# Two layer joins merged into one program per engine, key loads split in four, first queries loaded a stage earlier

**Profile.** The page is one execution under the profiler, slowest core; times in us unless marked ns, Lnnn a source line. Parts: engine busy times, 40 slices in busy tenths (PEclk is TensorE's granted clock), DMA queues, the critical chain, the costliest instruction groups (busy, mean ns, idle before and its releaser), DMA issues. The chain is left out here.

```text
span 2637.2 us, 51130 instructions
## 1 busy us (share of the span) xinstructions
PE 2113.7 (80%) x20792; PEld 1377.3 (52%) x20792; DVE 1414.5 (54%) x2978; ACT 1016.3 (39%) x1954; POOL 862.2 (33%) x1440
## 2 busy tenths in 40 slices
PE   6888879997763477878875377788887699999997
PEld 4666645554432344555454244554466466666664
DVE  5777643324854567656734566657735434334332
ACT  2222211111325456667844456667852121221120
POOL 2444411113541765532450666423452200000000
PEclk9999989998985566776685566765687799999999
DMA  3000000003295100000054110010004000000000
GB/s 123 2 1 2 1 0 1 0 0 109 80 159 61 14 15 13 14 14 14 7 72 47 14 14 14 14 14 2 2 3 147 0 9 9 8 0 8 8 8 16
DMA packets 92569, 68.59 MB, mean 26 GB/s; under 512 B 56547, under 2 KB 83683, under 8 KB 92227
## 3 DMA queue, kind: packets, MB, share of 16 engines
q1 hardware_dynamic: 88800, 59.08, 10.9%
q10 hardware_dynamic: 3555, 6.49, 1.7%
HBM read 43.99 MB, written 20.97 MB: 25 GB/s over the span
## 5 line engine op out<-in xcount | busy, mean ns | idle before, releaser
L1311 ACT ACTIVATE att_ps_s<-att_ps_s,att_neg_max 128x256 f32<-128x256 f32 (+7 forms) x512 | 365.8, 721 | 248.5 <-DVE att_neg_max L1182 248.0
L1380 PE MATMUL att_ps_s<-k_all,att_q_blk 96*128 96x512 bf16 (+3 forms) x768 | 299.5, 490 | 110.7 <-ACT att_ps_s L1311 89.4
L1182 DVE TENSOR_REDUCE att_neg_max<-att_ps_s 128x1 f32<-128x640 f32 (+7 forms) x352 | 346.1, 1026 | 58.0 <-PE att_ps_s L1383 55.7
L1168 POOL TENSOR_TENSOR att_outer<-att_leaf,att_inverse 128x31 f32<-128x31 f32 (+15 forms) x496 | 251.9, 508 | 278.4 <-DVE att_leaf L1219 240.8
L1172 POOL TENSOR_TENSOR att_inverse<-att_inverse,att_outer 128x31 f32<-128x31 f32 (+15 forms) x496 | 268.6, 542 | 38.9
L1828 PE MATMUL moe_ps_y<-moe_w,moe_hT 128*128 128x256 f32 x1152 | 262.1, 381 | 3.1 <-DVE moe_hT L1715 3.1
L1812 PE MATMUL moe_ps_h<-moe_xT,moe_w 128*128 128x512 f32 x576 | 261.7, 598 | 0.0
L1726 DVE SCALAR_TENSOR_TENSOR moe_acc<-moe_ps_y,moe_comb,moe_acc 128x256 f32<-128x256 f32 x256 | 106.2, 477 | 288.4 <-PE moe_ps_y L1828 288.4
L1828 PEld LDWEIGHTS moe_ps_y<-moe_w,moe_hT 128*128 128x128 f32 x1152 | 219.3, 191 | 64.7 <-issue 32.5
L1336 ACT ACTIVATE att_probs<-att_ps_s 128x1024 f32<-128x1024 f32 x168 | 170.7, 1026 | 146.0 <-PE att_ps_p L1421 87.7
L1770 ACT ACTIVATE moe_hT<-moe_ps_h 128x512 f32<-128x512 f32 x128 | 69.5, 594 | 354.1 <-PE moe_ps_h L1812 288.6
(11 more groups left out here) (214 smaller groups left out, 3546.4 us busy)
## 6 DMA issues: line engine op xcount, KB each, us to landing
qk_parts<-rot_stage SPq DMA_DIRECT2D x8, 1536.0 KB, 5.9
att_q_blk<-qk_parts SPq DMA_DIRECT2D x192, 64.0 KB, 4.0
k_all<-qk_parts ACTq DMA_DIRECT2D x24, 256.0 KB, 23.3
k_all<-qk_parts SPq DMA_DIRECT2D x24, 256.0 KB, 11.3
x_rest<-x_sb SPq DMA_DIRECT2D x1, 4096.0 KB, 18.5
x_sb<-x_rest SPq DMA_DIRECT2D x8, 512.0 KB, 4.4
moe_w<-in_L_ffn_w SPq DMA_DIRECT2D x16, 256.0 KB, 5.7
out_x<-x_sb SPq DMA_DIRECT2D x8, 512.0 KB, 2.9
```

The lines of the kernel that those rows point to most:

```text
L1168: pool.tensor_tensor(t, leaf[:, k + 1:LEAF, k].unsqueeze(2).broadcast_to([P, below, w]), inverse[:, k, 0:w].unsqueeze(1).broadcast_to([P, ...
L1182: dve.tensor_reduce(neg_max[:, t.p % 2, t.a:t.a + n], room(t).rearrange("p (n w) -> p n w", n=n)[:, :, 0:W], AX, ALU.max, negate=True).the ...
L1311: last = act.activation(out, out, ACT.Exp, bias=neg_max[:, t.p % 2, h:h + 1], accum_out=total[:, t.p % 2, h:h + 1])
L1380: mm = pe.matmul(out[:, c:c + w], q_blk[0:KROWS, p % 3, h, :], k_all[0:KROWS, h, c:c + w], start=True, stop=not own)
```

**Timings so far.**

- median of three runs: 2648.28 us (2639.0 to 2648.73)
- profiled execution: 2639.01 us, span 2637.2 us
- TensorE matmul busy: 2113.7 us (80%)
- VectorE busy: 1414.5 us (54%)
- ScalarE busy: 1016.3 us (39%)
- GpSimd busy: 862.2 us (33%)
- granted TensorE clock, mean: 0.812

**Reference program.**

```python
x = x + ln(linear_attention(ln(x), Wq, Wk, Wv, Wo, bo))   # 16 heads of 16, elu + 1 features, causal prefix sums
x = x + ln(silu(ln(x) @ wg.T) * (ln(x) @ wu.T) @ wd.T)     # 768 hidden, int32 weights times 1/127
x = x + ln(attention(ln(x), Wqkv, bqkv, Wd, bd))           # causal softmax; A solves (I - tril(P, -1)) A = diag(P) V
x = x + ln(experts(ln(x)))                                 # 8 experts, top 2 of a softmax router, and a gated shared one
```

**Modification.** Linear attention and the gated FFN become one block, and so do the output projection and the experts: each engine goes from one to the other without a rendezvous. VectorE casts the FFN's weights, and measures and normalises its first group, inside the last eight tiles of linear attention. It measures and normalises the experts' first group inside the projection's last four groups. PSUM banks are shared between the halves, and waits guard the handover. In the rotary stage the 24 key loads are issued six at a time in groups 3 to 6, and in the last group ScalarE also issues the 12 loads of the first queries, into a tile that outlives the stage.

```diff
 # rotary_projection, ScalarE
-                    if g == GROUPS // 2 + 1:
-                        for c in range(4):
-                            load_keys(act, k_all, k_source(parts), 0, c, k_loaded[c])
+                    if GROUPS // 2 - 1 <= g < GROUPS - 1:
+                        c = g - GROUPS // 2 + 1
+                        load_keys(act, k_all, k_source(parts), 0, c, k_loaded[c])
+                    if last:
+                        load_queries(act, q_first, k_source(parts), 0, q_loaded[0])
...
 # softmax_and_solve, SyncE
-                for p in range(3):
-                    load_q(p)
+                for p in range(1, 3):
+                    load_queries(sp, q_blk[p % 3], src, p, q_loaded[p])
...
 # linear_attention_and_ffn, VectorE, end of step s of the tile loop
+                    if s == TILES - 3:
+                        dve.wait_ge(m["x_added"], GT)
+                        inputs(0)
+                    if s == TILES - 1:
+                        ffn_norm(0)
+                    if TILES - 8 <= s < TILES - 5:
+                        cast(s - TILES + 8)
+                run_steps(dve, GROUPS, ffn_step)
...
 # GpSimd, start of step s of its tile loop
+                    if s == TILES - 2:
+                        norm_power(ln_in, pool, 0)
...
 # ScalarE, after its tile loop
+                f_turned(0, 0)
+                run_steps(act, GROUPS, ffn_step)
...
 # TensorE, after its tile loop
+                pe.wait_ge(m["masked"], 2 * TILES)
                 turn(0)
-                pe.wait_ge(m["w_cast"], 3)
-                run_steps(pe, GROUPS, step)
+                pe.wait_ge(fm["w_cast"], 3)
+                pe.wait_ge(m["qk_taken"], TILES)
+                pe.wait_ge(m["state_masked"], TILES)
+                pe.wait_ge(m["y_biased"], TILES)
+                run_steps(pe, GROUPS, ffn_step)
...
 # VectorE's FFN step, first group only: before it measures group 1
+                        if c == 1 and first:
+                            dve.wait_ge(m["x_added"], TILES)
...
 # projection_and_experts, VectorE, end of a projection step
+                    if g == GROUPS - 4:
+                        inputs(0)
+                    if g == GROUPS - 3:
+                        norm(0)
+
+                dve.wait_ge(pm["w_loaded"], 32)
+                run_pairs(dve, GROUPS, project_step)
                 route(0, 0)
+                dve.wait_ge(pm["x_added"], GROUPS)
                 run_steps(dve, GROUPS, step)
...
 # TensorE
+                turn_a(0, 0)
+                pe.wait_ge(pm["w_loaded"], 32)
+                run_pairs(pe, GROUPS, project_step)
                 turn(0)
                 pe.wait_ge(w_loaded, 16 * (2 * NE + 3))
                 route(0, 0)
...
 # TensorE, experts' first two hidden products (they write the projection's PSUM banks)
-                    elif not (first and e < 2):
+                    elif first and e < 2:
+                        pe.wait_ge(pm["y_biased"], GROUPS - 1 + e)
+                    else:
                         pe.wait_ge(m["h_ready"], g * NX + max(e - 1, 0))
```

More of the change, by code:

```diff
@@ L86, in at_least, with run_steps, group_norm, norm_measure @@
         eng.wait_ge(sem, value)
-def linear_attention_layer(nc, x_sb, const, wq, wk, wv, wo, bo, x_dram, load_next):
+def run_steps(eng, n, step):
+    step(0, 0, True, False)
+    with eng.Fori(0, (n - 2) // 2) as i:
+        for j in range(2):
+            step(2 * i + 1 + j, (1 + j) % 2, False, False)
+    step(n - 1, (n - 1) % 2, False, True)
+def group_norm(sb, sem, name, eps, const):
+    return dict(eps=eps, passed=const["passed"], neg_half=const["neg_half"],
+                stats=sb(name + "_stats", [P, GT, 6]), mv=sb(name + "_mv", [P, GT, 2]),
+                var=sb(name + "_var", [P, GT]), rstd=sb(name + "_rstd", [P, GT]),
+                stats_done=sem(name + "_stats_done"), aggr_done=sem(name + "_aggr_done"),
+                var_done=sem(name + "_var_done"), rstd_done=sem(name + "_rstd_done"))
+def norm_measure(ln, dve, tile_of, g):
+    for i in range(GT):
+        last = dve.bn_stats(ln["stats"][:, i, :], tile_of(i))
+    last.then_inc(ln["stats_done"], 1)
+    hold(dve, ln["stats_done"], g + 1, ln["passed"])
+    for i in range(GT):
+        last = dve.bn_aggr(ln["mv"][:, i, :], ln["stats"][:, i, :])
+    last.then_inc(ln["aggr_done"], 1)
+    dve.wait_ge(ln["aggr_done"], g + 1)
+    dve.tensor_scalar(ln["var"][:], ln["mv"][:, :, 1], ln["eps"], None, ALU.add).then_inc(ln["var_done"], 1)
+def norm_power(ln, pool, g):
+    pool.wait_ge(ln["var_done"], g + 1)
+    pool.tensor_tensor(ln["rstd"][:], ln["var"][:], ln["neg_half"], ALU.pow).then_inc(ln["rstd_done"], 1)
+def norm_apply(ln, dve, out_of, tile_of, g, done):
+    dve.wait_ge(ln["rstd_done"], g + 1)
+    for i in range(GT):
+        last = dve.tensor_scalar(out_of(i), tile_of(i), ln["mv"][:, i, 0:1], ln["rstd"][:, i:i + 1],
+                                 ALU.subtract, ALU.mult)
+    last.then_inc(done, 1)
+def linear_attention_and_ffn(nc, x_sb, const, wq, wk, wv, wo, bo, x_dram, wi_gu, wi_d, ffn_loaded, load_next):
     with nc.cleanup_on_exit(), ExitStack() as ctx:
@@ L121, in linear_attention_layer @@
         rs_in, rs_out = sb("rs_in", [P, 2, GT]), sb("rs_out", [P, GT])
[L122 to L126, removed]
+        banks = ps("banks", [P, 8, 512])
+        ps_s = banks[:, 0:4].rearrange("p a (o e q) -> p a o e q", o=OCT, e=2)
+        ps_qk, ps_v, ps_o, ps_x = (banks[:, n] for n in range(4, 8))
         ps_xT, ps_y = ps_x[:, 0:C], ps_x[:, C:2 * C]
@@ L206, in add_to_x, with ffn_step @@
                     pool.tensor_tensor(x_sb[:, t, :], x_sb[:, t, :], z[:, t % GT], ALU.add).then_inc(m["x_added"], 1)
+                def ffn_step(g, b, first, last):
+                    if not last:
+                        norm_power(ln_in, pool, g + 1)
+                    norm_power(ln_out, pool, g)
+                    pool.wait_ge(fm["y_normed"], g + 1)
+                    xs = x_sb[:].rearrange("p (g i) c -> p g i c", i=GT)[:, g]
+                    pool.tensor_tensor(xs, xs, f_z[:], ALU.add).then_inc(fm["x_added"], 1)
                 rstd_of_x(0)
                 for s in range(-1, TILES + GT + 1):
+                    if s == TILES - 2:
+                        norm_power(ln_in, pool, 0)
                     if is_tile(s):
@@ L226, in _ @@
                         advance(s)
+                run_steps(pool, GROUPS, ffn_step)
             @blk.vector
@@ L314, in norm_y, with inputs, ffn_norm, ffn_step @@
                                       ALU.subtract, ALU.mult).then_inc(m["y_normed"], 1)
+                def inputs(g):
+                    norm_measure(ln_in, dve, lambda i: x_sb[:, g * GT + i, :], g)
+                def ffn_norm(g):
+                    norm_apply(ln_in, dve, lambda i: f_norm[:, i, :], lambda i: x_sb[:, g * GT + i, :], g, fm["normed"])
+                def ffn_step(g, b, first, last):
+                    for c in range(MC):
+                        if c == 1 and first:
+                            dve.wait_ge(m["x_added"], TILES)
+                        if c == 1 and not last:
+                            inputs(g + 1)
+                        if c == 3 and not last:
+                            ffn_norm(g + 1)
+                        dve.wait_ge(fm["gate_grown"], g * MC + c + 1)
+                        dve.wait_ge(fm["up_done"], g * MC + c + 1)
+                        dve.scalar_tensor_tensor(f_hT[:, c, :], ps_up[:, c % 2, :], SCALE, f_gated[:, c % 2, :],
+                                                 ALU.mult, ALU.mult).then_inc(fm["h_ready"], 1)
+                    dve.wait_ge(fm["y_done"], g + 1)
+                    norm_measure(ln_out, dve, lambda i: f_ps_y[:, i, :], g)
+                    if not first:
+                        dve.wait_ge(fm["x_added"], g)
+                    norm_apply(ln_out, dve, lambda i: f_z[:, i, :], lambda i: f_ps_y[:, i, :], g, fm["y_normed"])
+                def cast(n):
+                    dve.wait_ge(ffn_loaded, 48)
+                    src, out = ((wi_gu[:, 0], w_gu[:, 0]), (wi_gu[:, 1], w_gu[:, 1]), (wi_d[:], w_d))[n]
+                    dve.tensor_copy(out, src).then_inc(fm["w_cast"], 1)
                 dve.wait_ge(x_loaded[0], 16)
@@ L347, in features_turned @@
                     act.wait_ge(m["phi_turned"], t + 1)
-                    act.copy(turned[:].rearrange("p a k t -> p (a k t)"), ps_qk[:]).then_inc(m["phiT_ready"], 1)
+                    act.copy(turned[:].rearrange("p a k t -> p (a k t)"), ps_qk).then_inc(m["phiT_ready"], 1)
                 def input_turned(t):
@@ L371, in _, with f_turned, ffn_step @@
                 act.wait_ge(m["zeros_set"], 3)
+                def f_turned(g, b):
+                    act.wait_ge(fm["x_turned"], g + 1)
+                    for k in range(KC):
+                        last = act.copy(f_xT[:, b, k, :], f_ps_T[:, k, :])
+                    last.then_inc(fm["xT_ready"], 1)
+                def ffn_step(g, b, first, last):
```

(128 more changed lines are left out.)

255 lines of the change are left out of this document (33 added, 222 removed).

**Effect.** The kernel now needs 1.5% less time.

The changed kernel takes 2605.55 us (2600.62 to 2608.76) against 2647.65 for the kernel before (the medians of four runs each; the 2648.28 above is that of the first three): ratio 0.9848, 95% interval 0.9827 to 0.9869, 42 us less. The profiled execution took 2600.62 us, span 2598.6.

What follows compares the result with a forecast made beforehand. The prediction took the kernel as six programs in a row with a rendezvous between them, the change acting on three joins and one stall: 10 + 16.5 + 5 + 14 = 45.5 us off 2648.28 gives 2602 us, range 2587 to 2617.

Steps and rivals of the forecast that it cites:

- the rotary stage: ScalarE's 24.88 us idle time after issuing 24 key loads: six loads fit a group's 6.60 us gap, gain 16.5 us.
- the first join: From layer one (linear attention) to layer two (FFN): gate product 11.5 us earlier, 2 us of pace, 3.5 charged, net 10.
- the softmax stage's start: Attention stage started at 808.82, waiting for queries; the memset it also needs ends at 803.44: gain 5 us.
- the last join: Projection's final addition to experts' first Silu: first group prepared inside the projection, VectorE's chain 3.6 us longer, gain 14 us.
- the gains carry through the softmax stage: The attention stage between the joins is unchanged, so the whole 45.5 us of gains reaches the kernel's time.
- The strongest way to slower: No ScalarE issue hides, VectorE's added 6.4 us land whole, joins gain nothing: 2670 us; slower by over 0.5%, chance 0.03.

**Why the prediction was right, and where its reasons were not.**

**The outcome.** The kernel went from 2647.65 to 2605.55 us, inside the forecast of 2602 (2587 to 2617). The cause is idle time taken out at four places. In the profiled executions the first join gave 10.5 us, the rotary stage 15.1, the softmax stage's start 5.4 and the last join 9.9: 40.9 in sum, against a forecast of 10 + 16.5 + 5 + 14 = 45.5. With the loads put back as they were and the programs merged the kernel took 2625.81 us, so the loads carry about 20 us and the joins the rest.

**The rotary stage: the size about right, the price of a load wrong.** The prediction priced a load at 25.45/24 = 1.06 us of ScalarE's time, and took the gain, 16.5 us, to be ScalarE's stall cut to what fits the idle time of a group. The stall did go, and 15.1 us came; but a load costs ScalarE 0.54 us when six go together and 0.58 when twelve do, and ScalarE's standing still was not the whole cost. With the 24 loads back in one go the first twelve took 7.24 us, at a DMA share of 0.85, and the last twelve 18.1 us, at 1.08. So the 1.06 is a mean, and its larger part is ScalarE held up while the DMA engines are full; that the transfers do this is read from the share, and no run tells it from a limit of the queue. With all 24 issued by SyncE ScalarE was free, its sixth group took 18.0 us, and the rotary stage still took 185.9 us, against 177.1 in the kernel before and 162.0 in the change: a store of parts was issued late, behind the loads, took 31.0 us to land, and ScalarE stood idle for 31.87 us two groups on. Twelve per group from ScalarE made the stage 171.7 us, though their issue hid: a store in the other queue took 26.9 us to land, and in the last group ScalarE stood idle for 15.75 us in place of 7.92. Six per group from SyncE made it 162.6, with no wait for a store. So the main cause is that a burst of loads can't hide behind groups that each must also store their parts, while six loads and a store fit the 18 us of a group. With portions of six, the engine that issues them is of no account. The Trainium skill, in "DMA: Bandwidth & Descriptors", section "Issuing engines are not separate DMA queues", says that transfers of all issuing engines run on the same 16 DMA engines and that issuing from several saves only sequencer time; the runs agree, with 162.6 us from SyncE against 162.0 from ScalarE.

**The first join: right.** Forecast 10 us, measured 10.5. The gap from the last linear-attention product to the first gate product fell from 15.0 to 2.1 us; VectorE's casts, statistics and normalisation between the tiles put off the end of linear attention by 4.3 us, where 3.5 were charged. So the gate product began 8.6 us earlier, and the rest is TensorE's pace behind the join, for which 2 us were forecast (granted clock 1.00 in place of 0.86). Merging without the early preparation left a gap of 12.7 us and the rotary stage began 5.9 us later than in the change: more than half of this gain is the preparation, the rest the merging. Both shares are rough, because this first layer alone took 608.7 to 612.3 us in five further runs that have it as in the change.

**The softmax stage's start: right.** With the first queries loaded a stage earlier the forecast was 5 us less, and 5.4 were measured. The first scores now follow the memset that they also need (it ends at 777.76, they start at 777.81), as was read from the kernel before.

**The last join: mis-sized, 9.9 us for 14.** The prediction let the first Silu come 14 us earlier, with the projection 3.6 us longer and 2.8 us from its last addition to the Silu. Counted from the projection's first load the Silu came 10.5 us earlier. The step that failed is the charge of 3.6 us for the experts' statistics and normalisation inside the projection, which grew by 5.8 instead; from the addition to the Silu it took 4.16 us. VectorE's normalisation, 1.38 us in the kernel before, took 3.40, because it ran into GpSimd's addition of 2.44 us; moved to where GpSimd is not adding, it took 1.38 again, and the stretch from the projection's first load to the experts' first accumulation shrank by 4.2 us (part of it a wait of VectorE that was filled). The Trainium skill, in "SBUF — State Buffer", section "Who interferes with whom", says that some VectorE instructions use a port pair shared with GpSimd, and that the one that issues second then waits until the other's instruction is done; the trace agrees, with 3.40 against 1.38 us. A second loss was not foreseen either. The router's subtraction on 128x32, 0.19 us in the kernel before, took 2.11 beside the projection's last addition, more than the 1.4 us between 2.8 and 4.16. First the kernel before, then the change:

```profile
2075.67 0.19 DVE L1680 TENSOR_TENSOR moe_logits<-moe_logits,moe_top 128x32 f32<-128x32 f32 x1
```

```profile
2037.80 2.11 DVE L1599 TENSOR_TENSOR moe_logits<-moe_logits,moe_top 128x32 f32<-128x32 f32 x1
```

TensorE, idle for 4.08 us until the Silu behind it, then did the first output products at a slower pace, 6.20 us for sixteen where the kernel before took 3.62 (the granted clock was 0.58 from 2042.8 to 2048.9, so mostly the lower of its two levels, 1.2 and 2.4 GHz, and 0.99 in the rest of the experts):

```profile
2042.82 6.20 PE L1780 MATMUL moe_ps_y<-moe_w,moe_hT 128*128 128x256 f32 x16 [4.08 <-ACT moe_hT L1706]
```

Little of this is a new loss: in the kernel before, the sixteen hidden products ahead of the Silu ran slow, 9.37 us where eight take 3.60 later, and from the first Silu to the first accumulation it is 7.44 us now and was 6.88. So the 4.1 us missing at this join are 2.2 in the projection, 1.4 up to the Silu and about half a us behind it.

**That the gains carry through the softmax stage: right as far as can be read.** The 2.2 us that this stage took longer are within what one program there varies: 1195.4 us in the change, and from 1192.9 to 1205.7 in six further runs with the same computing instructions in that stage. No cause is claimed for that spread; the granted clock was 0.64 in the change and 0.63 in the longest of them.

**The strongest way to slower** (2670 us) needed ScalarE's issue to stay in the open in five groups, and the joins to gain nothing. Neither came: the issue of six hid whole, and that of the twelve query loads lengthened one idle time of ScalarE by 2 us.

**What to carry to other kernels.**

Before blaming an engine that stands still while it issues transfers, read the DMA share of the same stretch, and then who waits for the other transfers in it. Here, at a share of 1.02, another issuer moved the stall and spreading the transfers removed it; with portions of six the share still reached 1.01 and nothing waited, so the share alone doesn't tell. Work that prepares the next stage belongs into an engine's waits in the stage before, and on VectorE away from GpSimd's long additions in SBUF (3.40 us beside one, 1.38 away from it); merging the programs without moving the preparation brought 3 of 9.9 us at one join. Read small gains by stage: a long stage with unchanged instructions moved by up to 13 us from one execution to another.

**What the hardware showed that was not expected.**

- The issue of a key load has no fixed price. From ScalarE it was 0.53 to 0.60 us in portions of six or twelve, issued at a DMA share of 0.61 to 0.87, and 1.06 for 24 in one go, at 1.02. From SyncE it was 29.65 / 24 = 1.24 for 24 in one go and 7.44 / 6 = 1.24 in a portion of six, at 0.93 to 1.07; there each portion stands right behind a store in the same queue. The share isn't all of it: twelve query loads, a quarter of the size, were issued by ScalarE in 6.01 us at a share of 1.22. Why is open.
- A VectorE operation of 0.19 us took 2.11 beside an addition of GpSimd's that had begun 0.28 us before it; statistics in the same place were not held up (1.40 us beside an addition, 1.40 without one). That the addition is the reason was not tested for this operation; it is read from the trace, where the two end within 0.1 us of each other.
